# Attention block on one core: moved blocks in two halves, an earlier fill slot, and the product with V ahead of the transposes of P

## The edit

The moved blocks go through HBM and back in two halves. `p_scr` has eight blocks of columns instead of four, the read is eight transfers instead of four, and the first four wait for the middle of the product that frees the buffer (`half_pv_done`) instead of its end. A half of the buffer is now one contiguous piece of its partitions. ScalarE copies half 0 in the same step as before but after the bank's copy, and half 1 in the next step. The fill slots of the fourth QKV pair begin at 45 instead of 49, and four projection slots move to 57 to 63; two of the four low parts of `h` go from GpSimd to VectorE, and their slots become 40 to 43. VectorE takes the maximum of a tile before it turns one, and turns it in the step before. TensorE does the product with V ahead of the step's transposes of P.

```diff
-QKV_SLOTS = [b + 2 * c for b in (1, 13, 29, 49) for c in range(CHUNKS)]
-VT_SLOTS = [b + 7 + 2 * j for b in (1, 13, 29, 49) for j in range(PIECES)]
-PROJ_SLOTS = [25, 27, 41, 43, 45, 47, 61, 63]
+QKV_SLOTS = [b + 2 * c for b in (1, 13, 29, 45) for c in range(CHUNKS)]
+VT_SLOTS = [b + 7 + 2 * j for b in (1, 13, 29, 45) for j in range(PIECES)]
+PROJ_SLOTS = [25, 27, 41, 43, 57, 59, 61, 63]
...
-H_SLOTS = [40, 42, 44, 46]
+H_SLOTS = [40, 41, 42, 43]
...
-    p_scr = nc.dram_tensor("p_scr", [GRP // 2, QUADS, P128, 2, S // QUADS], fp32, kind="Internal").ap()
+    p_scr = nc.dram_tensor("p_scr", [GRP // 2, 2 * QUADS, P128, 2, P128], fp32, kind="Internal").ap()
...
         def by_quads(keys, half):
-            return keys.rearrange("p (t j s) -> p j t s", j=QUADS, s=SQ)[:, half * QUADS // 2:(half + 1) * QUADS // 2]
-        def moved(pt, blocks):
-            return pt[:, 1].rearrange("p t s -> p (t s)").rearrange("p (q t s) -> p q t s", q=2 * QUADS, s=SQ)[:, :, blocks, :]
+            return keys[:, half * HALF:(half + 1) * HALF].rearrange("p (t j s) -> p j t s", j=QUADS, s=SQ)
+        def moved(pt, t):
+            return moved_half(pt, t // QUADS).rearrange("p (q t s) -> p q t s", q=2 * QUADS, s=SQ)[:, :, t % QUADS, :]
         def moved_half(pt, half):
-            return moved(pt, slice(half * ST // 2, (half + 1) * ST // 2)).rearrange("p q t s -> p q (t s)")
+            return pt[:, 1].rearrange("p t s -> p (t s)")[:, half * S:(half + 1) * S]
...
# write_turned, read_turned
-                             prob[:, i % 2, :].rearrange("p (j f) -> p j f", j=QUADS)).then_inc(p_out[i % 2], 16)
-            def read_turned(k, pv):
-                if pv is None:
-                    sp.wait_ge(p_out[1], 16)
-                else:
-                    sp.wait_ge(pv_done, pv)
-                for j in range(QUADS):
-                    sp.dma_start(pt_lo[j * SQ:(j + 1) * SQ, 1].rearrange("p t s -> p (t s)")
-                                 .rearrange("p (a f) -> p a f", a=QUADS).bitcast(fp32),
-                                 p_scr[k, j].rearrange("(a p) x f -> p a (x f)", p=SQ)).then_inc(pt_in[j], 16)
+                             prob[:, i % 2, :].rearrange("p (j f) -> p j f", j=2 * QUADS)).then_inc(p_out[i % 2], 16)
+            def read_turned(k, products):
+                for half in range(2):
+                    if products is None:
+                        sp.wait_ge(p_out[1], 16)
+                    else:
+                        sp.wait_ge(half_pv_done if half == 0 else pv_done, products[half])
+                    for j in range(QUADS):
+                        dst = moved_half(pt_lo, half)[j * SQ:(j + 1) * SQ].rearrange("p (a f) -> p a f", a=QUADS)
+                        sp.dma_start(dst.bitcast(fp32), p_scr[k, half * QUADS + j].rearrange("(a p) x f -> p a (x f)", p=SQ)
+                                     ).then_inc(pt_in[half][j], 16)
...
# pv_group
-                    if g % 2 == 1 and t == ST - 1 and not (isinstance(count, int) and count == PAIRS * N_IMG * GRP):
+                    if g % 2 == 1 and t == ST // 2 - 1 and not (isinstance(count, int) and count == PAIRS * N_IMG * GRP):
                         pe.wait_ge(p_out[1], 16 * moved_group(P, 2 * g) + 32)
...
+                    if g % 2 == 1 and t == ST // 2 - 1:
+                        last.then_inc(half_pv_done, 1)
...
# TensorE, each step
-                    if not by_moves(i):
-                        transpose_p(P, i)
                     if i % 2 == 0:
                         back, g = product_at(i)
                         if back == 0 or p > 0 or has_prev:
                             pv_group(P + back, (p + back) % 2, g, product_count(P, i))
+                    if not by_moves(i):
+                        transpose_p(P, i)
...
# ScalarE: moved_hi takes one half; each step
-                    elif i % 2 == 0 and i > 2:
-                        moved_hi(P, i // 4 - 1, None if at_first(P) and i == 6 else product_count(P, i - 2))
+                    elif i % 2 == 1 and i > 3:
+                        moved_hi(P, i // 4 - 1, 1, None if at_first(P) and i == 7 else product_count(P, i - 3))
...
                         qkv32(n * PAIRS + j[0], j[0] % PAIRS, j[1])
+                    if i % 4 == 2 and i > 2:
+                        moved_hi(P, i // 4 - 1, 0, None if at_first(P) and i == 6 else product_count(P, i - 2))
...
# VectorE, each step
-                    if by_moves(i):
-                        turn_tile(P, i)
                     if i + 2 < TILES:
                         max_tile(P, i + 2)
                     elif p < PAIRS - 1 or has_next:
                         max_tile(P + 1, i + 2 - TILES)
+                    if by_moves(i + 1):
+                        turn_tile(P, i + 1)
...
+                        if (k := found(H_SLOTS, q - 1)) is not None and k < 2:
+                            h_lo_tile(n + 1, k)
...
# GpSimd, each step
-                    if has_next and (k := found(H_SLOTS, q)) is not None:
+                    if has_next and (k := found(H_SLOTS, q)) is not None and k >= 2:
                         h_lo_tile(n + 1, k)
```

More of the change, by code:

```diff
@@ L211, in build @@
         pv_done = sem("pv_done")
+        half_pv_done = sem("half_pv_done")
         qkv_done = sem("qkv_done")
@@ L249, in build @@
         moved_lo_done = sem("moved_lo_done")
-        h_lo_done = sem("h_lo_done")
+        h_lo_done = [sem(f"h_lo_done{i}") for i in range(2)]
         half_set = sem("half_set")
@@ L260, in build @@
         p_out = [sem(f"p_out{i}") for i in range(2)]
-        pt_in = [sem(f"pt_in{i}") for i in range(QUADS)]
+        pt_in = [[sem(f"pt_in{h}{i}") for i in range(QUADS)] for h in range(2)]
         r_out = sem("r_out")
@@ L359, in load_stat @@
                 if use < 2:
-                    sp.wait_ge(h_lo_done, KT * m - KT + use + 1)
+                    sp.wait_ge(h_lo_done[0], 2 * m - 2 + use + 1)
                 else:
@@ L512, in body @@
                         store_res(n - 1, c)
-                    if (c := proj_at(q + 1, has_prev, has_next)) is not None:
+                    if (c := proj_at(q, has_prev, has_next)) is not None:
                         load_res(n - 1, c)
@@ L523, in body @@
                             else:
-                                sp.wait_ge(h_lo_done, KT)
+                                sp.wait_ge(h_lo_done[1], 2)
                             load_x(n + 1, X_SLOTS[q])
                     if i % 4 == 0 and i > 0:
-                        read_turned(i // 4 - 1, None if at_first(P) and i == 4 else product_count(P, i))
+                        read_turned(i // 4 - 1, None if at_first(P) and i == 4 else (moved_group(P, i) - 1, product_count(P, i)))
                     if i == 0 and (p > 0 or has_prev):
-                        read_turned(3, product_count(P, 0))
+                        read_turned(3, (P * (TURNED // 2) - 1, product_count(P, 0)))
                 if has_prev and has_next:
@@ L537, in _ @@
             over_images(sp, body)
-            read_turned(3, product_count(PAIRS * N_IMG, 0))
+            read_turned(3, (PAIRS * N_IMG * (TURNED // 2) - 1, product_count(PAIRS * N_IMG, 0)))
             sp.wait_ge(scores_done, (PAIRS * N_IMG - 1) * TILES)
@@ L543, in _ @@
                 sp.dma_start(K[:, 0, m - WRING, :, 0:HALF].bitcast(fp32), w).then_inc(last_w_in, 16)
-            sp.wait_ge(h_lo_done, KT * N_IMG)
+            for i in range(2):
+                sp.wait_ge(h_lo_done[i], 2 * N_IMG)
             sp.wait_ge(v_lo_done, PAIRS * N_IMG * PIECES)
@@ L600, in h_ready @@
                 pe.wait_ge(h_hi_done, (m + 1) * KT)
-                pe.wait_ge(h_lo_done, (m + 1) * KT)
+                for i in range(2):
+                    pe.wait_ge(h_lo_done[i], (m + 1) * 2)
             def proj_chunk(m, c, ring, loads):
@@ L782, in pt_hi_tile, with moved_hi @@
                     nc.scalar.copy(pt_half(pt_hi, i, half), ps_t_half(half)).then_inc(pt_hi_done, 1)
-            def moved_hi(P, k, pv):
+            def moved_hi(P, k, half, pv):
                 for j in range(QUADS):
-                    act.wait_ge(pt_in[j], 16 * (P * TURNED // 2 + k + 1))
+                    act.wait_ge(pt_in[half][j], 16 * (P * TURNED // 2 + k + 1))
                 if pv is not None:
                     act.wait_ge(pv_done, pv)
-                for half in range(2):
-                    nc.scalar.copy(moved_half(pt_hi, half), moved_half(pt_lo, half).bitcast(fp32)).then_inc(moved_hi_done, 1)
+                nc.scalar.copy(moved_half(pt_hi, half), moved_half(pt_lo, half).bitcast(fp32)).then_inc(moved_hi_done, 1)
             def qkv32(P, p, c, bank=ps_f[:], count=None):
@@ L864, in body @@
                         pt_hi_tile(P, i)
-                    elif i % 2 == 0 and i > 2:
-                        moved_hi(P, i // 4 - 1, None if at_first(P) and i == 6 else product_count(P, i - 2))
-                    elif i == 2 and (p > 0 or has_prev):
-                        moved_hi(P - 1, 3, product_count(P, 0))
```

(32 more changed lines are left out.)

## The program it belongs to

```python
h = _group_norm(x, norm_w, norm_b)                      # x: (16, 512, 32, 32) fp32, 32 groups
qkv = einsum('nchw,oc->nohw', h, qkv_w) + qkv_b         # 8 heads of 64, S = 1024 positions
attn = softmax(einsum('nhds,nhdt->nhst', q, k) * 64 ** -0.5)
out = einsum('nhst,nhdt->nhds', attn, v)
out = einsum('nchw,oc->nohw', out, proj_w) + proj_b
return out + x
```

## Baseline

| | |
|---|---|
| median of 3 runs | 4525.21 us (4517.58 to 4529.32) |
| profiled execution: time, span | 4544.82 us, 4543.0 us |
| mean granted TensorE clock | 0.971 of full speed |
| busy: TensorE products, VectorE, ScalarE, GpSimd | 90%, 68%, 63%, 64% |
| transfers | 585,942 packets, 938.53 MB, mean 207 GB/s |
| chain that ended last | PE 42%, DMA 27%, issue 7%, ACT 7%, SPq 6%, POOL 6%, DVE 5% |

### Profiler output for the unedited kernel

The page is one execution under the profiler, slowest core; times in us unless marked ns, Lnnn a source line. Parts: engine busy times, 40 slices in busy tenths (PEclk is TensorE's granted clock), DMA queues, the critical chain, the costliest instruction groups (busy, mean ns, idle before and its releaser), DMA issues.

```text
span 4543.0 us, 74229 instructions
## 1 busy us (share of the span) xinstructions
PE 4087.2 (90%) x23168; PEld 3462.9 (76%) x23168; DVE 3098.9 (68%) x4032; ACT 2860.5 (63%) x4881; POOL 2885.6 (64%) x1738
## 2 busy tenths in 40 slices
PE   6889989999898998999989989998999989999896
PEld 5677778777777777777778777777777777777785
DVE  6666767667676666767667676676766767676674
ACT  4566666666666665666666666666666666666563
POOL 3567666666666666666666656666666666566653
PEclk9999999999999999999999999999999999999998
DMA  7767777777777777777777777777777777777675
GB/s 228 196 171 208 219 208 204 202 219 215 203 213 199 209 214 209 217 205 202 215 203 217 210 203 210 211 215 203 204 206 214 216 203 213 198 211 214 182 217 158
DMA packets 585942, 938.53 MB, mean 207 GB/s; under 512 B 46544, under 2 KB 318160, under 8 KB 585552
## 3 DMA queue, kind: packets, MB, share of 16 engines
q1 hardware_dynamic: 585552, 933.56, 74.1%
HBM read 521.81 MB, written 310.90 MB: 183 GB/s over the span
## 4 chain that ended last, share of the span: by engine, by line
PE 42%; DMA 27%; issue 7%; ACT 7%; SPq 6%; POOL 6%; DVE 5%; ACTq 1%; DVEq 0%; POOLq 0%
PE ps_f L581 15%; DMA pt_lo<-p_scr 14%; PE ps_o L674 12%; PE ps_s L651 9%; DMA p_scr<-prob 5%; PE ps_t L635 5%; SPq L424 4%; DMA Q<-kq 4%; ACT pt_hi L791 3%; POOL pt_lo L1172 3%; DMA r_scr<-rT 2%; DVE prob L922 2%; ACT kq L803 1%; DMA out<-res 1%; ACT prob L774 1%
## 5 line engine op out<-in xcount | busy, mean ns | idle before, releaser
L1172 POOL TENSOR_TENSOR pt_lo<-pt_lo,pt_hi 128x1024 fp32r<-128x1024 f32 x512 | 1221.5, 2386 | 851.0 <-ACT pt_hi L791 807.2
L910 DVE TENSOR_REDUCE nmax<-ps_s 128x1 f32<-128x1024 f32 x1024 | 1245.7, 1217 | 704.0 <-PE ps_s L651 660.9
L774 ACT ACTIVATE prob<-ps_s,nmax 128x1024 f32<-128x1024 f32 x1024 | 1147.2, 1120 | 660.0 <-DMA p_scr<-prob 548.1
L651 PE MATMUL ps_s<-K,Q 128*128 128x512 f32 x4096 | 1187.1, 412 | 165.1 <-DMA Q<-kq 111.9
L581 PE MATMUL ps_f<-h_hi,w_ring 128*128 128x512 f32 x3024 | 1056.8, 411 | 202.8 <-ACT kq L803 124.2
L674 PE MATMUL ps_o<-pt_hi,V 128*128 128x256 f32 x4096 | 1061.3, 295 | 39.5 <-DMA p_scr<-prob 19.0
L674 PE MATMUL ps_o<-pt_lo,V 128*128 128x256 f32 x4096 | 1034.9, 288 | 0.0
L651 PEld LDWEIGHTS ps_s<-K,Q 128*128 128x128 f32 x4096 | 737.6, 192 | 343.9 <-DMA Q<-kq 106.1
L791 ACT CAST pt_hi<-pt_lo 128x1024 fp32r<-128x1024 f32 x512 | 511.2, 1046 | 658.2 <-DMA pt_lo<-p_scr 626.6
L581 PEld LDWEIGHTS ps_f<-h_hi,w_ring 128*128 128x128 f32 x3024 | 582.0, 192 | 391.6 <-ACT kq L803 168.1
L674 PEld LDWEIGHTS ps_o<-pt_hi,V 128*128 128x128 f32 x4096 | 803.0, 196 | 61.4 <-DMA p_scr<-prob 22.9
(11 more groups left out here) (99 smaller groups left out, 3612.0 us busy)
## 6 DMA issues: line engine op xcount, KB each, us to landing
p_scr<-prob SPq DMA_DIRECT2D x512, 512.0 KB, 3.7
pt_lo<-p_scr SPq DMA_DIRECT2D x1024, 256.0 KB, 4.8
w_ring<-w_scr SPq DMA_DIRECT2D x251, 512.0 KB, 3.7
K<-K SPq DMA_DIRECT2D x256, 256.0 KB, 5.9
x_t<-x SPq DMA_DIRECT2D x64, 512.0 KB, 4.9
Q<-kq SPq DMA_DIRECT2D x256, 128.0 KB, 4.4
R<-r_scr SPq DMA_DIRECT2D x128, 256.0 KB, 3.9
res<-x SPq DMA_DIRECT2D x120, 256.0 KB, 3.6
```

What stands on the lines that cost most here:

```text
L651: last = nc.tensor.matmul(ps_s[:, i % 2, half * HALF:(half + 1) * HALF], Q[:, par, hd, t * P128:(t + 1) * P128], keys, start=(hl == 0), st ...
L774: nc.scalar.activation(prob[:, i % 2, :], ps_s[:, i % 2, :], ACT.Exp, bias=nmax[:, i % 2:i % 2 + 1], accum_out=rsum[:, par, i:i + 1]).then ...
L910: nc.vector.tensor_reduce(nmax[:, i % 2:i % 2 + 1], ps_s[:, i % 2, :], AX, ALU.max, negate=True).then_inc(max_done, 1)
L1172: nc.gpsimd.tensor_tensor(moved_half(pt_lo, half), moved_half(pt_lo, half).bitcast(fp32), moved_half(pt_hi, half).bitcast(fp32), ALU.subtr ...
```

## Measured

Run time stayed within half a per cent, up by 0.38%.

The changed kernel took 4549.64 us (median of 20 runs, 4531.11 to 4559.61) beside 4530.78 us for the kernel before (20 runs). The ratio is 1.0038, 95% interval 1.0026 to 1.0051: slower by 0.4%, about 19 us. Its profiled execution took 4554.38 us, span 4552.6 us, mean granted clock 0.967. The changed kernel's lines are numbered a little later: 584 is the chunk line 581 of before, 655 the scores, 678 the product with V, 639 the transposes of P, 788 and 926 ScalarE's copy and VectorE's subtraction behind them.

The account below looks back on a forecast made before the run. TensorE, 90% busy, was taken to set the time. From 4525 us, 110 for bank waits and 55 for waits for Q came off and 60 of charges went on: 4420 us, range 4320 to 4560, chance of faster 0.74.

Parts of the forecast that it names:

- the product ahead of the transposes only moves about 1 us within a step: On TensorE, doing the product with V before the transposes of P shifts about 1 us within a step; no term in the sum.
- The waits for ScalarE to empty the PSUM bank of the QKV and projection chunks: On TensorE, waits of 124.2 and 78.5 us, largely from ScalarE's copy order; 110 of 202.7 us come back.
- The waits for Q: On TensorE, 111.9 us in 32 waits; moving the next image's pair to slot 45 frees half, about 55 us.
- The smaller packets: On the DMA queues, about 390,000 packets more on top of 585,552; part of the 60 us charged.
- the fear: On the 16 DMA engines, a quarter of 92 ns per added packet, 560 us, fills them: about 4620 us; slower, chance 0.19.
- all side costs: Smaller packets on the queues, GpSimd's later split of K and Q, h_lo ready four steps earlier: 60 us charged together.
- The earlier turn on VectorE: On VectorE, turning a tile earlier hides some of the smaller packets' cost; no size of its own.

## Looking back

### Why the prediction was wrong

The forecast was 4420 us, a gain of 105; the change cost 19. The main cause, shown from both sides, is the product with V put ahead of the transposes of P. With that order alone undone the changed kernel was at 0.9875 of the kernel before (4486.67 us beside 4544.22 us on the same chip) instead of 1.0038; with that order alone made in the kernel before, it was at 1.0168 (4631.14 us beside 4554.06). Both are about 75 us. That the order costs this is shown; the way by which it does is read from the traces and was not tested link by link. The other 50 us or so of the miss were not pinned on one part.

- **The step that failed: "the product ahead of the transposes only moves about 1 us within a step".** It was priced at nothing, as work that only changes places. But the transposes head a chain, TensorE to ScalarE's copy to VectorE's subtraction, and both engines take their other work in order behind it. Product first, the transposes start later by a whole product and by whatever that waits for: on average 3.74 us after the scores of their step in the changed kernel and 0.99 us with the order undone, so by nearly 3 us and not 1. VectorE's idle time before the subtraction rose from 190 to 590 us in the changed kernel, to 629 us with the order alone, and fell to 197 us with the order alone undone. The Trainium skill, TensorE: Matmul & The Clock Gate, section "Architectural detail: the array is 16× 32×32, not 1× 128×128", says that ScalarE and VectorE are strict first-in, first-out queues; the 590 us that VectorE stood before the subtraction agree.
- **How that came back to TensorE.** Its waits for VectorE's results before the product were 8.1 us in the kernel before, 72.2 in the changed one and 21.7 with the order undone. The weight loads of the transposes waited for VectorE's subtraction 46.7, 119.7 and 25.0 us, and 132.3 us with the order alone. But other waits shrank as much, so the total of TensorE's idle time does not show the cost: 455.8 us before, 451.9 with the order alone. Its busy time shows it, for the same 23,168 products: 4087.2 us before, 4179.2 with the order alone, 4163.9 in the changed kernel, 4076.5 with the order undone.
- **The waits for ScalarE to empty the PSUM bank of the QKV and projection chunks, priced at 110 of 202.7 us: right in direction, the size too low.** All 202.7 us went, with either order of TensorE; 27.1 us for VectorE's projection result came in their place, 43.4 us with the transposes first. That ScalarE's copies of the moved blocks (those of P that go through HBM) were the reason was not tested alone, and the order of TensorE alone took these waits down to 96.3 us.
- **The waits for Q, half of 111.9 us for the move from slot 49 to 45: right.** 55.4 us were left, in 17 instead of 32 times, and at the places that were named: those of pair 1 stayed (65.0 us, now 54.8), those of the next image's pair went (46.8 us, now 0.6).
- **The smaller packets: the fear was wrong, and already by its own numbers.** It was that even a quarter of today's 92 ns a packet would fill the engines. A quarter of 2240 us, 560 us, on top of the 3366 us that the engines were busy (0.741 x 4543) makes 86% of the span, and does not fill them. The halved pieces alone cost 0.47%, about 21 us of the 60 charged for all side costs; what the others, the later split of K and Q on GpSimd and the earlier low parts of `h`, came to was not measured. The extra engine time was (0.775 x 4576.6 - 0.741 x 4543.0) us = 181 us an engine for 24,576 more packets each, 7 ns a packet, and not 23 ns or more.
- **Two waits that the sum did not have.** The product with V must now see the writes of the tiles of P that VectorE turned landed at its middle instead of its last block: TensorE waited 94.1 us for them instead of 19.0, and 124.0 us with the transposes first. And before the first scores of an image it stood 39.2 us in 13 times, 39.1 us with the transposes first, where the kernel before has hardly 2 us. They may be why even without the costly order the gain was 1.25% (57 us) and not the forecast 2.3%, but this is not shown: with the wait and the reads both put back to the product's end the changed kernel was slower by 0.7%, not faster.
- **The earlier turn on VectorE, taken as something that "hides some": under-rated.** With it undone in the changed kernel the time was 1.0647 of the kernel before. The rest of the change is a gain only with that turn: with both orders undone, TensorE's and VectorE's, it stood at 1.0224.

The parts do not add up one by one, since each moves the waits of the others: the transposes first were worth 1.6% of the kernel before with the earlier turn and 4.2% without.

### What to carry to other kernels

When two pieces of work on the busiest engine change places, the sum of that engine's work does not change, but the start of whatever waits behind each does: ask which of the two heads a chain through other engines, and do that one first; the one whose result is needed later, or which may have to wait itself, goes behind it. Before pricing a reorder at nothing, look at the idle time in front of the followers, engine by engine, and afterwards at busy time as well as at waits: here the waits only changed places, and the loss stood in the busy time. Where a transfer is released earlier, look for the wait that has to move earlier with it, and for the producer (here the turn on VectorE) that must come earlier to meet it.

### What the runs showed of the hardware

Two thirds more packets for the same bytes hardly loaded the queue: with the pieces of the moved blocks cut from 2 KB and 1 KB to 1 KB and 512 B in the kernel before, the share rose from 74.1 to 77.5%, and it was 74.8% in the changed kernel. The landing of a 512 KB write took 3.5 and 3.7 us in the runs with the large pieces and 3.4 to 4.2 us in those with the small ones. The Trainium skill, DMA: Bandwidth & Descriptors, section "Specifications", gives 512 B as the least size for line rate; the pieces here stop at that size, and the bytes moved at a mean of 205 GB/s with the small pieces alone, beside 207. Line rate itself no run here shows.

A wait of TensorE can cost more than its length. At the start of an image of the changed kernel TensorE stood idle for 2.88 us before the scores; in the windows of the profile (us, busy time and count of each engine, granted clock, DMA share, GB/s) the stretch after it ran at half the clock, the lower level of 1.2 GHz:

```profile
1990.00:1998.00 8.00, 5.10 (x26) 3.73 (x24) 3.77 (x6) 3.71 (x6) 3.24 (x2) 1.00 0.48 143
1998.80:2002.20 3.40, 3.40 (x16) 3.26 (x16) 1.11 (x2) 0.00 (x0) 0.00 (x0) 0.51 0.27 93
```

This wait comes 13 times, 39.2 us, and as often and as long (39.1 us) with the transposes first; with VectorE's turn put back into its own step it was 5.1 us in 13 times. So it goes with VectorE's order, and not with TensorE's; why TensorE waits there was not tried by itself.
